# Blanking a scatter region: thirty-two block transfers spread over the attention slots, or eight single-tile transfers placed by a fetched row

## The chip, the core and the metric

The kernel runs on one core of a Trainium2 chip. The metric is the device time in microseconds of one execution, as the median of repeated runs. The core has TensorE (PE), VectorE (DVE), ScalarE (ACT), GpSimd (POOL) and SyncE (SP), each with an instruction queue of its own that runs in order, and 16 DMA engines that serve the transfers that SP, ACT and POOL issue.

## The reference

One post-norm decoder layer in float32 over 16 sequences of 128 tokens (2048 tokens, width 256):

```
x = layernorm(x + self_attention(x))            # 16 heads of 64, causal
x = layernorm(x + cross_attention(x, context))  # the mask leaves each query one key
x = layernorm(x + moe(x))

def moe(x):                                     # 8 experts, the best two per token
    shared = silu(x @ sh_up_w + sh_up_b) @ sh_down_w + sh_down_b
    scores = softmax(x @ gate_w.T)
    topk_w, topk_i = top_k(scores, 2);  topk_w /= topk_w.sum()
    h  = silu(x @ up_w[e] + up_b[e]);   ye = h @ down_w[e] + down_b[e]
    return shared + sum over the two experts of topk_w * ye
```

Because the mask of the cross attention leaves one key to each query, it comes down to a product of the context with one 256x256 matrix, which the kernel forms from the value and output weights.

## The kernel before

**The two stages.** Tokens are handled in four groups (`g`, 512 tokens each). The first stage is the self attention in 32 slots: a slot is two heads for one group, so a group takes eight slots. In slot `p` PE forms the scores of slot `p`, transposes the probabilities of slot `p - 1` and multiplies them with the values (line 724; the last of these matmuls raises `pv_done`, so `pv_done` counts finished slots 1 to 32), and in between projects the heads to come. Behind the slots of a group, in the slots of the next, follow its layer norms, the cross attention, the router's logits, the choice of two experts, and each row's place in its expert's region. The second stage runs 39 tiles of 128 gathered rows through their experts, in a software pipeline of transposing, up, silu, transposing, down.

**The scatter and the gather.** `xg_dram` is a scratch array in DRAM: eight regions (one per expert) of 2176 rows of 258 floats, and one blank tile of 128 rows behind them. POOL scatters each group's rows with eight indirect DMAs (`send`, line 519; `sent[g]` counts them): a row goes to its expert's region at its rank there. SP gathers tiles of 128 consecutive rows (line 399) for PE. The first 17 tiles (`EARLY`) come from full blocks of groups 0 to 2; the other 22 need the counts of all groups. The last tile of an expert is only partly filled, so the 128 rows behind an expert's last row have to hold a blank row (zeros, and an id that is not used).

**How the blank rows are written before.** DVE works out the first free row of each region (`pad_row`, line 1398, raising `pads_ready`). SP, when it comes to tile 17, waits for that, reads the eight rows one by one into a register and issues eight transfers of 128 rows from the constant tile `blank` (line 392), then waits for those, for the last group's sends (line 394) and for the second list of tiles (line 395) before it goes on gathering.

**Expert weights.** 18 halves of expert weights (`STAGED`, 256 KB each) go through two staging buffers `ex_raw[i % 2]`. SP issues load `i` as soon as POOL has split half `i - 2` into a high and a low part (line 333, `ex_split`). POOL's split `i` (lines 430 and 432, a cast and a subtraction) waits for load `i`, and for the attention's last use of the weights that it overwrites. POOL's queue is written out by hand (lines 553 to 578): after two splits come `x2_lo(0)`, `send(0)`, `x2_lo(1)`, splits 2 to 6, `send(1)`, splits 7 to 13, `x2_lo(2)`, splits 14 to 16, `send(2)`, split 17, `hidden_lo` of groups 0 to 2, and then the 39 `send_y` of the tiles. `x2_lo` and `hidden_lo` are the low parts of activations (two subtractions each, lines 508 and 515).

**The seam between the stages.** PE goes into the tiles after `ex_split` has reached 18 (line 903) and the first list is there. SP issues the first gather after that list (line 384; DVE writes it at line 1380) and after the sends of groups 0 to 2 have landed (line 386). PE transposes gathered tile 0 (line 845), ACT takes it (line 1064), DVE forms its low part (line 1436), and only then tile 1 is transposed. DVE has to add the last group's cross attention (line 1275) ahead of that in its queue.

Of the kernel before, what the change touches and what calls it, by code (L numbers as in the profile page):

```python
# [9 lines left out]
I32 = mybir.dt.int32  # L10
BF16 = mybir.dt.bfloat16
ALU = mybir.AluOpType
# [3 lines left out]
P = 128  # L16
SEQS, S, D = 16, 128, 256
HEADS, DH = 16, 64
TOK = SEQS * S
KT = D // P  # L20
GROUP = 512
G = TOK // GROUP
# [3 lines left out]
SLOTS = 2 * UNITS  # L26
# [3 lines left out]
NE = 8  # L30
# [15 lines left out]
XW = D + 2  # L46
ID, SECOND = D, D + 1
REGION = TOK + P
XG_ROWS = NE * REGION + P
# [5 lines left out]
STAGED = ((8, 0), (8, 1), (0, 0), (0, 1), (1, 0), (2, 0), (2, 1), (3, 0), (4, 0), (4, 1), (1, 1), (5, 0), (6, 0), (6, 1),  # L55
          (3, 1), (7, 0), (5, 1), (7, 1))
# [7 lines left out]
def decoder_program(nc, x, x_t, ctx_t_in, w_quads, w_cross, w_experts, w_gate, col_bias, row_bias, down_bias,  # L64
                    out):
    st = ExitStack()
    with st:
        def sb(name, shape, dt=F32):
            return st.enter_context(nc.sbuf_tensor(name, shape, dt))

        def sem(name):
            return st.enter_context(nc.semaphore(name))
# [30 lines left out]
        blank = sb("blank", [P, XW])  # L103
# [18 lines left out]
        ranked = sb("ranked", [P, 2, GT, NE])  # L122
        place_f = sb("place_f", [P, 2, GT])
        sel_col = sb("sel_col", [P, 2])
        pad_f = sb("pad_f", [P, NE])
        pad_base = sb("pad_base", [P, NE])
        pad_row = sb("pad_row", [P, NE], I32)
        nmr = sb("nmr", [P, G, GT])
        place = sb("place", [P, G, 2, GT], U32)
        whole = sb("whole", [P, NE + 1])  # L130
# [66 lines left out]
        def last_in_turn_slot(i):  # L197
# [28 lines left out]
        pv_done, ot_hi_ready, ot_ready = sem("pv_done"), sem("ot_hi_ready"), sem("ot_ready")  # L226

        dve_step = sem("dve_step")
        padded, pads_ready, cols_turned, cols_taken = (sem("padded"), sem("pads_ready"), sem("cols_turned"),
                                                       sem("cols_taken"))  # L230
        rows_zeroed, in_up_rows, in_rows, rows_ready = (sem("rows_zeroed"), sem("in_up_rows"), sem("in_rows"),
                                                        sem("rows_ready"))
        sel_col_ready, sel_ready = sem("sel_col_ready"), sem("sel_ready")
# [67 lines left out]
        @block.sync  # L301
        def _(sp):

            def load_part(quad, i):
                part = PARTS[i]
                b = quad % 2
                sp.dma_start(w_raw[:, b, part, :].rearrange("p a (k n) -> p a k n", k=KT),
                             w_quads[quad, :, part, :, :]).then_inc(in_raw[i][b], 16)

            def load_xt(b):  # L310
                src = x_t[:, slices(b, GROUP)].rearrange("(k p) n -> p k n", p=P)
                sp.dma_start(xt_raw[b], src).then_inc(in_xt[b], 16)

            def load_x(b):
                sp.wait_ge(xt_ready, b + 1)
                sp.dma_start(xacc[:, slices(b, GT), 0:D], x[slices(b, GROUP), :].rearrange("(t p) d -> p t d", p=P)
                             ).then_inc(in_x[b], 16)

            def load_first(part):
                sp.dma_start(w_raw[:, 0, part, :].rearrange("p (k n) -> p k n", k=KT), w_quads[0, :, part, :, :]  # L320
                             ).then_inc(in_quad[part], 16)

            def load_cross(b):
                if b > 0:
                    sp.wait_ge(wvo_step, b)
                sp.dma_start(ex_raw[:, :, :], w_cross[b]).then_inc(in_cross, 16)

            def load_expert(i):
                e, half = STAGED[i]
                if i == 0:  # L330
                    sp.wait_ge(wvo_step, G)
                elif i >= 2:
                    sp.wait_ge(ex_split, i - 1)
                sp.dma_start(ex_raw[:, i % 2, :], w_experts[half, e, :, :]).then_inc(in_ex[i % 2], 16)

            load_first(Q)
            for k in range(KT):
                sp.dma_start(xt_raw[0][:, k, :], x_t[slices(k, P), 0:GROUP]).then_inc(in_xt0[k], 16)
            load_first(K)
            load_first(V)  # L340
            load_part(1, 0)
            load_part(1, 1)
            load_part(0, 2)
            load_x(0)
            sp.wait_ge(q_split, 1)
            sp.wait_ge(k_split, 1)
            load_part(2, 0)
            load_part(1, 2)
            sp.wait_ge(v_split, 1)
            load_part(2, 1)  # L350
            load_xt(1)
            sp.wait_ge(w_split[0], 1)
            load_part(3, 0)
            sp.wait_ge(w_split[2], 1)
            load_part(2, 2)
            sp.wait_ge(w_split[1], 1)
            load_part(3, 1)
            load_xt(2)
            load_xt(3)
            sp.wait_ge(w_split[2], 2)  # L360
            load_part(3, 2)
            sp.wait_ge(in_up_rows, 16)
            load_cross(0)
            load_x(1)
            load_cross(1)
            sp.wait_ge(rows_zeroed, 1)
            for a in range(2):
                up, low = 32 * a, 64 + 32 * a
                sp.dma_start(rows_raw[up:up + 1, 0:NX * D], up_rows.rearrange("(o c) p -> o (c p)", o=1)
                             ).then_inc(in_rows, 16)  # L370
                sp.dma_start(rows_raw[up:up + 1, NX * D:(NX + 1) * D], row_bias[D:2 * D].unsqueeze(0)
                             ).then_inc(in_rows, 16)
                sp.dma_start(rows_raw[low:low + 1, 0:NX * D], down_bias.rearrange("(o e) d -> o (e d)", o=1)
                             ).then_inc(in_rows, 16)
            sp.wait_ge(blank_ready, 1)
            sp.dma_start(xg_dram[NE * REGION:XG_ROWS, :], blank[:, :]).then_inc(padded, 16)
            load_cross(2)
            load_x(2)
            load_cross(3)
            load_x(3)  # L380
            for i in range(len(STAGED)):
                load_expert(i)

            sp.wait_ge(lists_ready, 1)
            for g in range(G - 1):
                sp.wait_ge(sent[g], 16 * 2 * GT)
            for i in range(TILES):
                if i == EARLY:
                    sp.wait_ge(pads_ready, 1)
                    for e in range(NE):  # L390
                        pad = sp.value_load(pad_row[0:1, e:e + 1], min_val=0, max_val=NE * REGION - P)
                        sp.dma_start(xg_dram[bass.ds(pad, P), :], blank[:, :]).then_inc(padded, 16)
                    sp.wait_ge(padded, 16 * (NE + 1))
                    sp.wait_ge(sent[G - 1], 16 * 2 * GT)
                    sp.wait_ge(lists_ready, 2)
                row = sp.value_load(list_row[0:1, i:i + 1], min_val=0, max_val=XG_ROWS - P)
                if i >= XR:
                    sp.wait_ge(xg_ready, i - XR + 1)
                sp.dma_start(xg[:, i % XR, :], xg_dram[bass.ds(row, P), :]).then_inc(in_xg[i % XR], 16)

            for b in range(YR):
                sp.wait_ge(y_sent[b], 16 * len(range(b, TILES, YR)))
            for g in range(G):
                src = y_dram[slices(g, 2 * GROUP), :].rearrange("(t p c) d -> p t c d", p=P, c=2)
                sp.dma_start(yg[g], src).then_inc(in_y[g], 16)
            for g in range(G):
                sp.wait_ge(x3_ready, g + 1)
                dst = out[slices(g, GROUP), :].rearrange("(t p) d -> p t d", p=P)
                sp.dma_start(dst, xacc[:, slices(g, GT), 0:D]).then_inc(out_done, 16)
            sp.wait_ge(out_done, 16 * G)  # L410
# [3 lines left out]
        def _(pool):  # L414
# [45 lines left out]
            def tables():  # L460
# [2 lines left out]
                nc.gpsimd.memset(upto[:, :, :], 1.0)  # L463
                nc.gpsimd.iota(base_f[:, :], pattern=[[REGION, NE]], base=0, channel_multiplier=0,
                               allow_small_or_imprecise_dtypes=True)
                nc.gpsimd.iota(pad_base[:, :], pattern=[[REGION, NE]], base=0, channel_multiplier=0,
                               allow_small_or_imprecise_dtypes=True)
                nc.gpsimd.iota(tile_no[:, 0:EARLY], pattern=[[1, EARLY]], base=0, channel_multiplier=0,
                               allow_small_or_imprecise_dtypes=True)
                nc.gpsimd.iota(tile_no[:, EARLY:TILES], pattern=[[1, LATER]], base=0, channel_multiplier=0,  # L470
# [48 lines left out]
            def send(g, part=slice(0, 2 * GT)):  # L519
                if g == 0:  # L520
                    pool.wait_ge(id_ready, 1)
                pool.wait_ge(place_ready, g + 1)
                for c in range(part.start, part.stop):
                    i, j = divmod(c, GT)
                    pool.indirect_dma_start(xg_dram, bass.IndirectOffsetOnAxis(ap=place[:, g, i, j:j + 1], axis=0),
                                            xacc[:, g * GT + j, :], None).then_inc(sent[g], 16)
# [596 lines left out]
        def _(dve):  # L1123
# [270 lines left out]
            def list_later():  # L1394

                counts = fr_bank[:, GT * NE:GT * NE + NE]
                c, a, moved = need[:, :], whole[:, 0:NE], count[:, 3, :]
                nc.vector.tensor_tensor(pad_row[:, :], counts, pad_base[:, :], ALU.add).then_inc(pads_ready, 1)
                yield from tiles_in(counts, P / 2 - 0.5, c)
                at = issue(nc.vector.tensor_tensor(c, c, a, ALU.subtract))  # L1400
                yield
# [205 lines left out]
```

## Time and profile before

| | us |
|---|---|
| median of 3 runs | 536.37 |
| lowest, highest | 533.64, 537.53 |
| profiled execution | 531.94 |
| its span, first to last instruction | 530.2 |
| PE busy, DVE busy | 453.8, 335.1 |
| ACT busy, POOL busy | 272.8, 179.1 |

The profiled execution is one run, 4.43 us below the median. Its span lies 1.74 us under its own time; that rest is outside the instructions. Durations below are those of this one execution. A row of a timeline gives the start, the length, the engine, the line, the operation with its tiles and, in brackets, how long the engine stood idle before it and what ended that. A row of the DMA issues ends with the time from the issue to the landing of the data.

### The profile page before, as it was taken

What the parts mean: (1) busy time and instruction counts of PE and PEld (TensorE: products, weight loads), DVE (VectorE), ACT (ScalarE), POOL (GpSimd) and SP (SyncE); (2) the same over time, 40 slices, a digit from 0 to 9 for tenths busy, and PEclk for the clock granted to TensorE, in tenths of its full rate; (3) what the DMA queues carried; (4) which work ended last, traced back from release to release, by engine and by line L of the source; (5) the groups of instructions that cost most, each with busy time, mean ns of one, the idle gap of its engine ahead of it and who ended that gap; (6) DMA issues with size and microseconds to landing.
All of it is one profiled execution on the core that took longest, in us unless ns stands there. A gap on an engine that the chain in (4) does not pass through costs nothing.

```text
span 530.2 us, 11085 instructions
## 1 busy us (share of the span) xinstructions
PE 453.8 (86%) x3599; PEld 399.1 (75%) x3599; DVE 335.1 (63%) x1381; ACT 272.8 (51%) x862; POOL 179.1 (34%) x179
## 2 busy tenths in 40 slices
PE   7999989999999999999999998666899799997000
PEld 6878878888898888898888787555899698996000
DVE  4386685557885556975556978284566346565595
ACT  3685557647667547667556757413332143433033
POOL 2994650400000320004184234751156443434000
PEclk9999999999999999999999998877999999999555
DMA  7811222201000111001032211202134422331813
GB/s 234 285 61 42 92 81 81 81 1 41 1 1 2 41 41 41 2 1 41 22 109 91 61 41 41 71 16 55 45 98 161 134 68 91 120 102 70 317 44 115
DMA packets 24414, 40.33 MB, mean 76 GB/s; under 512 B 3119, under 2 KB 13379, under 8 KB 24355
## 3 DMA queue, kind: packets, MB, share of 16 engines
q1 hardware_dynamic: 19404, 27.88, 17.0%
q0 software_dynamic: 3408, 9.34, 4.7%
q10 hardware_dynamic: 1547, 2.40, 1.5%
q8 instruction: 31, 0.51, 0.4%
q14 instruction: 24, 0.20, 0.1%
HBM read 26.98 MB, written 12.63 MB: 75 GB/s over the span
## 4 chain that ended last, share of the span: by engine, by line
PE 69%; DVE 14%; ACT 10%; DMA 3%; issue 2%; POOL 1%; SPq 0%; ACTq 0%; POOLq 0%; DVEq 0%
PE bank L261 16%; PE bank L263 14%; PE bank L262 14%; PE bank L724 5%; PE bank L686 5%; PE bank L697 4%; ACT probs L984 4%; PE bank L746 3%; DVE xacc L1548 2%; PE bank L855 2%; DVE ot_lo L1191 1%; PE bank L845 1%; PE bank L767 1%; DVE stats L1230 1%; PE bank L869 1%
## 5 line engine op out<-in xcount | busy, mean ns | idle before, releaser
L984 ACT ACTIVATE probs<-probs,negmax 128x128 f32<-128x128 f32 x256 | 99.7, 394 | 50.4 <-DVE negmax L1166 50.4
L261 PE MATMUL bank<-w_hi,ot_hi 128*128 (+1 forms) x284 | 84.3, 297 | 8.7 <-ACT qkv L955 4.8
L262 PE MATMUL bank<-w_lo,ot_hi 128*128 (+1 forms) x284 | 81.6, 287 | 0.0
L263 PE MATMUL bank<-w_hi,ot_lo 128*128 (+1 forms) x284 | 81.1, 286 | 0.0
L1166 DVE CUSTOM_DVE_ANT_0 probs<-bank,mask 128x128 f32<-128x128 f32 x256 | 61.1, 285 | 18.8 <-PE bank L686 18.7
L261 PE MATMUL bank<-xt_hi,w_hi 128*128 128x512 f32 x144 | 62.0, 430 | 5.7 <-ACT qkv L947 2.2
L261 PEld LDWEIGHTS bank<-w_hi,ot_hi 128*128 128x128 f32 x284 | 55.2, 194 | 13.0 <-ACT qkv L955 7.1
L530 POOL DMA_INDIRECT y_dram<-qkv,w_raw x39 | 37.9, 972 | 70.9 <-DVE qkv L1448 69.4
L947 ACT ACTIVATE qkv<-bank,cols 128x512 f32<-128x512 f32 x64 | 42.4, 680 | 29.0 <-PE bank L263 29.0
L263 PE MATMUL bank<-xt_hi,w_lo 128*128 128x512 f32 x144 | 57.1, 397 | 0.0
L262 PE MATMUL bank<-xt_lo,w_hi 128*128 128x512 f32 x144 | 57.1, 396 | 0.0
L263 PEld LDWEIGHTS bank<-w_hi,ot_lo 128*128 128x128 f32 x284 | 55.4, 195 | 0.0
L262 PEld LDWEIGHTS bank<-w_lo,ot_hi 128*128 128x128 f32 x284 | 55.4, 195 | 0.0
L1176 DVE TENSOR_TENSOR probs<-probs,rsum 128x512 f32<-128x512 f32 x64 | 51.7, 807 | 2.2
L508 POOL TENSOR_TENSOR xt_lo<-w_raw,xt_hi 128x512 fp32r<-128x512 f32 x8 | 10.2, 1282 | 122.5 <-ACT w_raw L1047 122.5
L1191 DVE SCALAR_TENSOR_TENSOR ot_lo<-bank,cols,ot_hi 128x512 fp32r<-128x512 f32 x32 | 24.0, 749 | 43.0 <-ACT ot_hi L996 42.3
L1071 ACT ACTIVATE qkv<-bank 128x256 f32<-128x256 f32 x39 | 15.0, 384 | 68.3 <-PE bank L263 68.3
L984 ACT ACTIVATION_READ_ACCUMULATOR probs<-probs,negmax 128x1 f32 x256 | 48.8, 191 | 0.0
L261 PE MATMUL bank<-w_hi,xt_hi 128*128 128x256 f32 x160 | 48.1, 301 | 0.0
L263 PE MATMUL bank<-w_hi,xt_lo 128*128 128x256 f32 x160 | 45.5, 284 | 0.0
L262 PE MATMUL bank<-w_lo,xt_hi 128*128 128x256 f32 x160 | 45.4, 284 | 0.0
L1436 DVE TENSOR_TENSOR ot_lo<-bank,ot_hi 128x256 fp32r<-128x256 f32 x39 | 16.5, 424 | 44.8 <-ACT ot_hi L1064 44.6
(180 smaller groups left out, 1081.6 us busy)
## 6 DMA issues: line engine op xcount, KB each, us to landing
qkv<-xg_dram SPq DMA_DIRECT2D x39, 129.0 KB, 2.2
ex_raw<-in_w_experts SPq DMA_DIRECT2D x18, 256.0 KB, 2.7
w_raw<-in_w_quads SPq DMA_DIRECT2D x10, 256.0 KB, 6.7
xacc<-in_x SPq DMA_DIRECT2D x4, 512.0 KB, 3.7
ex_raw<-in_w_cross SPq DMA_DIRECT2D x4, 512.0 KB, 3.4
w_raw<-in_ctx_t_in ACTq DMA_DIRECT2D x4, 512.0 KB, 3.6
qkv<-y_dram SPq DMA_DIRECT2D x2, 1024.0 KB, 10.8
out<-xacc SPq DMA_DIRECT2D x4, 512.0 KB, 2.9
```

The source lines that it names most:

```text
L261: pe.matmul(o, a_hi, b_hi, start=first, stop=False)
L262: pe.matmul(o, a_hi, b_lo, start=False, stop=False)
L263: return pe.matmul(o, a_lo, b_hi, start=False, stop=last)
L530: pool.indirect_dma_start(y_dram, bass.IndirectOffsetOnAxis(ap=target[:, i:i + 1], axis=0), yt[:, i % YR, :], None).then_inc(y_sent[i % YR ...
L686: mm = pe.matmul(sc_bank[h][:, slices(j, P)], qt[s.ub][rows_h, s.pp, slices(j, P)], kt[s.ub][rows_h, s.pp, slices(j, P)], start=True, stop ...
L697: mm = pe.transpose(tr_bank[h][:, slices(j, P)], probs[:, 1 - s.par, h, slices(j, P)], ident[:, :])
L724: mm = pe.matmul(pv_bank[slices(h, DH), slices(j, P)], vb[:, j, c:c + DH], probs_t[:, h, slices(j, P)], start=True, stop=True)
L947: nc.scalar.activation(dst, pj_bank[f % 2][:, :], ACT.Identity, bias=cols[:, b:b + 1]).then_inc(qk_ready, 1)
L984: nc.scalar.activation(tile, tile, ACT.Exp, scale=-1.0, bias=negmax[:, s.par, h, j:j + 1], accum_out=sums[:, s.par, h, j:j + 1]).then_inc( ...
L1166: nc.vector.tensor_tensor_reduce(probs[:, s.par, h, slices(j, P)], sc_bank[h][:, slices(j, P)], mask[:, :], -SCALE, 3.0e38, ALU.add, ALU.m ...
L1176: nc.vector.tensor_tensor(tile, tile, rsum[:, h, :].unsqueeze(2).to_broadcast([P, GT, P]), ALU.mult).then_inc(probs_ready, 1)
L1191: nc.vector.scalar_tensor_tensor(out=ot_lo[:, s.pp, :], in0=pv_bank[:, :], scalar=v_bias(s), in1=ot_hi[:, s.pp, :].bitcast(F32), op0=ALU.a ...
```

## The change

The eight fetched-row transfers, `pad_row` with its two helpers, and the waits on them are taken out. In their place the whole region array is blanked ahead of the scatters. `fill(f)` for `f` from 0 to 31 writes 512 rows of one expert's region (the rows of group `g = f // 8` in expert `e = f % 8`) from `blank`, each row of the constant tile repeated four times: 512 rows of 1032 bytes, 0.53 MB. `fill(32)` writes the last 128 rows of all eight regions (1.06 MB) and the blank tile behind them. Fill `f` is issued by SP when `pv_done` has reached `3 + f`, and the last ones when it has reached 32. POOL waits ahead of `send(g)` for the eight fills of group `g`, and SP ahead of tile 17 for the last ten.

The weight loads are on the same queue and are written in between: loads 0 and 1 go ahead of all fills, load 2 behind fill 22, loads 3 and 4 behind fill 23, and so on by the expression in the diff, up to load 17 behind fill 32. Each of them still waits for its own `ex_split` too.

```diff
--- before.py
+++ after.py
@@ -122,9 +122,6 @@
         ranked = sb("ranked", [P, 2, GT, NE])
         place_f = sb("place_f", [P, 2, GT])
         sel_col = sb("sel_col", [P, 2])
-        pad_f = sb("pad_f", [P, NE])
-        pad_base = sb("pad_base", [P, NE])
-        pad_row = sb("pad_row", [P, NE], I32)
         nmr = sb("nmr", [P, G, GT])
         place = sb("place", [P, G, 2, GT], U32)
         whole = sb("whole", [P, NE + 1])
@@ -226,8 +223,8 @@
         pv_done, ot_hi_ready, ot_ready = sem("pv_done"), sem("ot_hi_ready"), sem("ot_ready")
 
         dve_step = sem("dve_step")
-        padded, pads_ready, cols_turned, cols_taken = (sem("padded"), sem("pads_ready"), sem("cols_turned"),
-                                                       sem("cols_taken"))
+        filled = [sem(f"filled{g}") for g in range(G)]
+        cols_turned, cols_taken = sem("cols_turned"), sem("cols_taken")
         rows_zeroed, in_up_rows, in_rows, rows_ready = (sem("rows_zeroed"), sem("in_up_rows"), sem("in_rows"),
                                                         sem("rows_ready"))
         sel_col_ready, sel_ready = sem("sel_col_ready"), sem("sel_ready")
@@ -332,6 +329,19 @@
                 elif i >= 2:
                     sp.wait_ge(ex_split, i - 1)
                 sp.dma_start(ex_raw[:, i % 2, :], w_experts[half, e, :, :]).then_inc(in_ex[i % 2], 16)
+
+            def fill(f):
+                g, e = divmod(f, NE)
+                if g == G:
+                    dst = xg_dram[0:NE * REGION, :].rearrange("(e r) d -> e r d", e=NE)[:, TOK:REGION, :]
+                    sp.dma_start(dst.rearrange("e p d -> p e d"), blank[:, :].unsqueeze(1).to_broadcast([P, NE, XW])
+                                 ).then_inc(filled[G - 1], 16)
+                    sp.dma_start(xg_dram[NE * REGION:XG_ROWS, :], blank[:, :]).then_inc(filled[G - 1], 16)
+                else:
+                    row = e * REGION + g * GROUP
+                    dst = xg_dram[row:row + GROUP, :].rearrange("(p b) d -> p b d", p=P)
+                    sp.dma_start(dst, blank[:, :].unsqueeze(1).to_broadcast([P, GROUP // P, XW])
+                                 ).then_inc(filled[g], 16)
 
             load_first(Q)
             for k in range(KT):
@@ -373,12 +383,20 @@
                 sp.dma_start(rows_raw[low:low + 1, 0:NX * D], down_bias.rearrange("(o e) d -> o (e d)", o=1)
                              ).then_inc(in_rows, 16)
             sp.wait_ge(blank_ready, 1)
-            sp.dma_start(xg_dram[NE * REGION:XG_ROWS, :], blank[:, :]).then_inc(padded, 16)
             load_cross(2)
             load_x(2)
             load_cross(3)
             load_x(3)
-            for i in range(len(STAGED)):
+            load_expert(0)
+            load_expert(1)
+            ahead = 2
+            for f in range(G * NE + 1):
+                sp.wait_ge(pv_done, min(3 + f, SLOTS))
+                fill(f)
+                while ahead < len(STAGED) and f >= 21 and ahead < 2 + 3 * (f - 21) // 2:
+                    load_expert(ahead)
+                    ahead += 1
+            for i in range(ahead, len(STAGED)):
                 load_expert(i)
 
             sp.wait_ge(lists_ready, 1)
@@ -386,11 +404,7 @@
                 sp.wait_ge(sent[g], 16 * 2 * GT)
             for i in range(TILES):
                 if i == EARLY:
-                    sp.wait_ge(pads_ready, 1)
-                    for e in range(NE):
-                        pad = sp.value_load(pad_row[0:1, e:e + 1], min_val=0, max_val=NE * REGION - P)
-                        sp.dma_start(xg_dram[bass.ds(pad, P), :], blank[:, :]).then_inc(padded, 16)
-                    sp.wait_ge(padded, 16 * (NE + 1))
+                    sp.wait_ge(filled[G - 1], 16 * (NE + 2))
                     sp.wait_ge(sent[G - 1], 16 * 2 * GT)
                     sp.wait_ge(lists_ready, 2)
                 row = sp.value_load(list_row[0:1, i:i + 1], min_val=0, max_val=XG_ROWS - P)
@@ -462,8 +476,6 @@
                 nc.gpsimd.memset(before_b[:, :], 1.0)
                 nc.gpsimd.memset(upto[:, :, :], 1.0)
                 nc.gpsimd.iota(base_f[:, :], pattern=[[REGION, NE]], base=0, channel_multiplier=0,
-                               allow_small_or_imprecise_dtypes=True)
-                nc.gpsimd.iota(pad_base[:, :], pattern=[[REGION, NE]], base=0, channel_multiplier=0,
                                allow_small_or_imprecise_dtypes=True)
                 nc.gpsimd.iota(tile_no[:, 0:EARLY], pattern=[[1, EARLY]], base=0, channel_multiplier=0,
                                allow_small_or_imprecise_dtypes=True)
@@ -520,6 +532,7 @@
                 if g == 0:
                     pool.wait_ge(id_ready, 1)
                 pool.wait_ge(place_ready, g + 1)
+                pool.wait_ge(filled[g], 16 * NE)
                 for c in range(part.start, part.stop):
                     i, j = divmod(c, GT)
                     pool.indirect_dma_start(xg_dram, bass.IndirectOffsetOnAxis(ap=place[:, g, i, j:j + 1], axis=0),
@@ -1395,7 +1408,6 @@
 
                 counts = fr_bank[:, GT * NE:GT * NE + NE]
                 c, a, moved = need[:, :], whole[:, 0:NE], count[:, 3, :]
-                nc.vector.tensor_tensor(pad_row[:, :], counts, pad_base[:, :], ALU.add).then_inc(pads_ready, 1)
                 yield from tiles_in(counts, P / 2 - 0.5, c)
                 at = issue(nc.vector.tensor_tensor(c, c, a, ALU.subtract))
                 yield
```

## Rows read from the trace of the kernel before

**Rows 1.** waits of SP's queue: line, releaser: us in total, times, longest.

```profile
SPq L334 <- POOL w_lo L432: 232.1, 16, 147.8
...
SPq L386 <- DMA xg_dram<-xacc,place: 19.0, 1, 19.0
...
SPq L395 <- DMA xg_dram<-xacc,place: 5.5, 1, 5.5
```

**Rows 2.** timeline of PE: start us, us, engine, line, operation.

```profile
273.00 1.09 PE L724 MATMUL bank<-probs_t,qkv 128*64 128x128 f32 x16
...
334.46 1.09 PE L724 MATMUL bank<-probs_t,qkv 128*64 128x128 f32 x16 [0.79 <-ACT probs_t L989]
```

**Rows 3.** timeline of POOL: start us, us, engine, line, operation.

```profile
244.84 0.61 POOL L430 CAST w_hi<-ex_raw 128x512 fp32r<-128x512 f32 x1 [2.46 <-PE bank L263]
...
334.62 1.00 POOL L525 DMA_INDIRECT xg_dram<-xacc,place  x1 [0.47 <-DVE place L1326]
...
343.52 0.96 POOL L525 DMA_INDIRECT xg_dram<-xacc,place  x1 [0.30 <-issue]
...
346.47 0.61 POOL L430 CAST w_hi<-ex_raw 128x512 fp32r<-128x512 f32 x1 [1.99 <-PE bank L263]
...
348.41 2.50 POOL L515 TENSOR_TENSOR xt_lo<-qkv,xt_hi 128x512 fp32r<-128x512 f32 x2
...
380.97 1.11 POOL L530 DMA_INDIRECT y_dram<-qkv,w_raw  x1 [15.97 <-DVE qkv L1448]
```

**Rows 4.** DMA issues, 88.5 to 89.1 us: KB, us to landing.

```profile
xacc<-in_x SPq DMA_DIRECT2D x1, 512.0 KB, 3.8
ex_raw<-in_w_experts SPq DMA_DIRECT2D x1, 256.0 KB, 4.0
```

**Rows 5.** DMA issues between 96 and 98 us.

```profile
ex_raw<-in_w_experts SPq DMA_DIRECT2D x1, 256.0 KB, 2.7
```

**Rows 6.** DMA issues, whole run: KB each, median us to landing.

```profile
qkv<-xg_dram SPq DMA_DIRECT2D x39, 129.0 KB, 2.2
...
out<-xacc SPq DMA_DIRECT2D x4, 512.0 KB, 2.9
...
xg_dram<-blank SPq DMA_DIRECT2D x9, 129.0 KB, 2.5
...
xg_dram<-xacc,place POOLq DMA_INDIRECT x32, 2.6
```

**Rows 7.** SP's queue, 225 to 450 us: start, us to last issue's end.

```profile
356.41 46.18 SPq L399 DMA_DIRECT2D qkv<-xg_dram  x17
...
403.58 9.69 SPq L392 DMA_DIRECT2D xg_dram<-blank  x8
...
419.50 29.36 SPq L399 DMA_DIRECT2D qkv<-xg_dram  x12
```

**Rows 8.** timeline of PE, the transposes of the first two tiles.

```profile
362.99 0.38 PE L845 MATMUL bank<-ident,qkv 128*128 128x128 f32 x2
...
367.01 0.66 PE L845 MATMUL bank<-ident,qkv 128*128 128x128 f32 x2 [3.64 <-DVE ot_lo L1436]
```

**Rows 9.** timeline of DVE: start us, us, engine, line, operation.

```profile
289.33 1.28 DVE L1239 TENSOR_SCALAR var_eps<-mv 128x4 f32<-128x4 f32 x1
...
349.75 1.19 DVE L1242 TENSOR_SCALAR rstd<-var_eps 128x4 int32<-128x4 int32 x1
...
355.24 0.18 DVE L1380 SCALAR_TENSOR_TENSOR list_row<-w_raw,tile_base 128x17 int32<-128x17 f32 x1
...
363.89 2.19 DVE L1275 TENSOR_TENSOR xacc<-xacc,w_raw 128x1024 f32<-128x1024 f32 x1 [6.50 <-ACT w_raw L1036]
...
380.80 1.38 DVE L1261 TENSOR_SCALAR xacc<-xacc,mv,rstd 128x256 f32<-128x256 f32 x4
```

**Rows 10.** two attention slots: length, busy us by engine.

```profile
204.04:213.34 9.30, 9.25 (x83) 8.09 (x82) 5.39 (x33) 6.35 (x22) 0.00 (x0) 1.00 0.18 59
...
283.95:294.26 10.31, 9.25 (x84) 8.08 (x83) 6.42 (x32) 6.46 (x22) 3.72 (x4) 1.00 0.33 102
```

## The prediction

> **What bounds the kernel now.** I read the page's busy shares first: PE leads with 453.8 of 530.2 us, so in most of the span only what holds PE up counts. Then I followed the chain of waits through the seam between attention and expert tiles, and from it back into the queues that feed the seam: SP's waits, POOL's timeline, the DMA issues, and last DVE's timeline beside POOL's.
>
> The waits of SP's queue [rows 1] show three things. Line 334, the expert loads, waits 232.1 us for POOL: the loads are early and stand ready long before POOL wants them. Line 386 waits for group 2's sends, and line 395 is held at tile 17 by a scatter, the last group's, not by a blank transfer.
>
> The seam is short of slack. POOL finishes split 16 and starts `send(2)` at 334.62, its eighth instruction starts at 343.52, and a send lands 2.6 us after its issue [rows 3, 6]: by about 346 the rows are in place. What then holds the first gather is the list, written at 355.24 for 0.18 us; the gather goes out at 356.41, one microsecond after it, and lands 2.2 us later, at 358.6 [rows 6, 7, 9]. PE transposes tile 0 at 362.99 and tile 1 at 367.01, the latter held by DVE, whose 2.19 us addition began at 363.89 [rows 8, 9]. So `send(2)` can land some 9 us later before the gather feels it, and the gather 4.4 us later before tile 0 does.
>
> **The change, part by part.**
>
> *Removed: the eight fetched-row transfers.* SP spends 9.69 us on them from 403.58 on, so the last is issued by 413.3 and, at 2.5 us to land, done by about 416 [rows 6, 7]. The gather behind them went out at 419.50 [rows 7], after a 5.5 us wait that the last sends ended [rows 1]. They were covered by those sends, which stay. Gain 0; if their bytes slowed the sends it could be at most the roughly 3 us between 416 and 419.5, and I take 0 because the wait is named after the scatter. `pad_row` is one small DVE operation of the size of the 0.18 us one [rows 9], overlapped with its neighbours: 0 to -0.2, taken as -0.1. The POOL iota goes long before the stage that matters.
>
> *Added: 33 fills.* The nearest transfer is the output's, 512 KB from SBUF to DRAM in 1 KB rows: 2.9 us [rows 6]. Most fills have a slot of 9.3 to 10.3 us [rows 10] to pass in, so the bytes are hidden; POOL's waits on `filled[g]` are met slots ahead of each `send`, and the tail's transfers have 60 us before tile 17. The first fills go at once, since their slots are over; they follow loads 0 and 1 on the queue. Cost 0, with the cover being those idle DMA engines.
>
> *Moved: the expert loads, behind the fills and `pv_done`.* This is the term that counts. Load 2 now waits for slot 25, whose last matmuls start at 273.00 and end at 274.1 [rows 2]; POOL's split 2 ran at 244.84 [rows 3]. POOL's queue runs in order, so `send(1)`, splits 3 to 17, `x2_lo(2)`, `send(2)` and the `hidden_lo` of three groups stand behind it. Up to slot 32 POOL keeps the pace of one or two splits a slot, with `send(1)` between, and splits 12 to 17 are still to do when slot 32 ends at 334.46 + 1.09 = 335.6 [rows 2]. From there:
>
> - Fill 29 and load 12 are issued within 0.5 us. A load right behind a 512 KB transfer took 4.0 us to land against 2.7 us alone [rows 4, 5]. Load 12 is there at 335.6 + 0.5 + 4.0 = 340.1.
> - A split takes 1.94 us (346.47 to 348.41) [rows 3]. Splits 12 and 13: 344.0. `x2_lo(2)`, two subtractions, 2.5 us [rows 3]: 346.5. Splits 14 and 15: 350.4.
> - Load 16 needs split 14's buffer (348.4) and lands 2.7 us later, 351.1; split 16 ends at 353.0.
> - `send(2)`: 8.9 us from the first to the last start (334.62 to 343.52), then 2.6 us to land: 364.5 [rows 3, 6].
> - The gather goes out 1.0 us later and lands after 2.2 us: 367.7. The list is long there.
> - From tile 0's transposes to tile 1's there is one ACT copy and one DVE subtraction, some 1.6 us in sum as an estimate from 0.38 us for the transposes [rows 8] and operations of like length behind them. Tile 1 is transposed at 369.3 instead of 367.01 [rows 8]: **+2.3 us**.
>
> Split 17, behind the last send (361.9 + 0.96), ends at 364.8, before the gather lands, and the three `hidden_lo` (2.5 us each [rows 3]) end near 372, before the first `send_y`, which ran at 380.97 [rows 3]; `x2_lo(2)` at 346.5 is ahead of its reader. Bounds of the term: if the fills delayed no load it would shrink by 1.3 us, to +1.0; if a fill occupied the engines twice as long as the output's transfer, loads 12, 15 and the splits behind them would each slip, by 2 to 3 us in all, to +5. Handovers that I counted as nothing sit on a chain of some fifteen steps, so I take +2.5. What PE does behind tile 1 shifts as a whole, for its next waits hang on the same DVE and ACT queues.
>
> *Moved with it: POOL's splits against DVE.* A 128x4 operation on DVE took 1.28 us at 289.33, and another 1.19 us at 349.75, where its like takes 0.18 [rows 9]; each ended with a POOL subtraction of splits or `hidden_lo`. The slot in which the first fell was 1.0 us longer than the same slot of the group before, with PE's 9.25 us unchanged [rows 10]. By my count two splits now meet the four Newton steps of slot 27 (289.5 to 293.4) and four fall into slot 31 (321 to 330), where before two did. I take **+1.5 us**, bounds 0 (as many meetings as before, elsewhere) and +4 (four more of about 1.0 us). The meetings at 349 to 353, with `hidden_lo`, go away, but the gather is later than what they would free.
>
> The sum is 2.5 + 1.5 - 0.1 = +3.9 us. Against the profile's own time that is 531.94 + 3.9 = 535.8; the median of the three runs lies 4.43 us higher, so I forecast 536.37 + 3.9 = **540.3 us**, slower by 0.7%.
>
> **A rule against the change.** At 380.80 DVE ran 1.38 us of two-operand scaling beside a `send_y` that took 1.11 us instead of 0.96 [rows 3, 9]: a cost of about 0.15 us. The Trainium skill, SBUF — State Buffer, section "Who interferes with whom", has DVE operations in a two-port mode lock GpSimd out of the port pair for their whole length, and with it the writing of descriptors; by that rule `send(2)`, which now runs beside the first layer norm's scaling of the last group, would wait for it in full. That is rival four.
>
> **The rivals.**
>
> 1. *Hidden after all* (chance 0.20): POOL works its queue off during the slots faster than I count, because a load and its split pair up better, and the gather lands by 365. For it: DMA engines are idle in most slots. Against: loads 12 to 17 can't start before slot 32 ends. The time is +0 to +1.5: 536.4 to 538.
> 2. *Not slower but faster* (0.05): moving `hidden_lo` out of 349 to 353 frees DVE from four held operations, about 1.0 us each, and its addition at 363.89 from another 1.0 (2.19 us for one held by the last `hidden_lo`) [rows 9]. PE would come to tile 1 some 4.6 us earlier, 531.8. It decides only if the gather lands before about 361, that is if the chain above is 7 us shorter than worked out; nothing in the rows is that much off.
> 3. *The fills crowd the loads* (0.17): each fill holds the queue twice as long, and the splits meet DVE four times more. +5 and +4: up to 545.4, with 543 as its middle.
> 4. *Sends held by DVE* (0.03): `send(2)` loses the 1.38 us of four scalings [rows 9], +1.4 on the forecast: 541.7.
>
> **How the numbers follow.** The forecast has 0.55; its own terms spread over 537.5 to 543.5. For this kernel 1%, 5.4 us, is about what a measurement can tell from no change: 531.0 and 541.7 are the marks. Of the forecast's 0.55 I put 0.35 below 541.7 and 0.20 above; rival 1 is all within; rival 3 all above; rival 4 half and half; rival 2 mostly within, 0.02 beyond. Faster 0.03, same 0.59, slower 0.38. The range reaches down to the low bounds of both terms (537.4) less some 2 us for the scatter of the runs (533.64 to 537.53), and up to rival 3's end: 535.5 to 546.
>
> **What would show it.** Right: `send(2)` starts near 353 and the first gather goes out near 365.5; PE stands idle from 363 to the gather's landing; the gather of tile 17 still waits for the last sends and not for fills; small DVE operations of 1.2 us in slots 27 and 31. Wrong: a first gather that goes out before 361; fills that land in more than 4 us; a tile 17 that moves forward against tile 16; or a longer PE wait inside the slots before slot 22, where only fills are new.

## The result, and the profile after

| | changed kernel | kernel before, same chip |
|---|---|---|
| median, us | 541.83 | 534.83 |
| lowest, highest | 540.67, 544.43 | 533.09, 540.09 |
| profiled execution | 542.50 | 531.94 |

The ratio is 1.0129, 95% interval 1.0095 to 1.0162: the change makes the kernel slower by 7.0 us, where 3.9 us had been forecast. The absolute time lies in the forecast's range, but its likeliest verdict, within 1%, did not come about. Executions of a kernel fall into a fast and a slow state: ratios here take the fast ones alone, medians take all.

The two profiled executions lie 10.6 us apart, more than the medians. Of that, 2.4 to 2.5 us are there by slot 5 and stay constant to slot 26, while 22 fills go by: the first input took 7.13 us to land instead of 6.07 and the first projections ran at a lower granted clock (0.69 from 5 to 15 us, against 1.00), ahead of any fill. The kernel before, profiled once more in experiment 5, comes almost as late to slot 26 (286.20, against 283.95 and here 286.46), so that part need not be the change's. Another 1.5 us lies in slot 31, to which the experiments come back. Nearly all the rest lies in the seam. From slot 32's last matmuls (338.61 here, 334.46 before) to the transposes of tile 1 the kernel before takes 32.55 us [rows 2, 8], the changed one 38.33. From there to the end it is 163.9 against 163.2.

PE's timeline of the changed kernel (start us, us, engine, line, operation, idle time before and what ended it) at tiles 0 and 1:

```profile
374.55 0.66 PE L858 MATMUL bank<-ident,qkv 128*128 128x128 f32 x2 [10.29 <-DMA qkv<-xg_dram]
...
376.94 0.66 PE L858 MATMUL bank<-ident,qkv 128*128 128x128 f32 x2 [1.73 <-DVE ot_lo L1448]
```

PE stands idle for 10.29 us, and what ends that is the gather: before, the gather was there 4.4 us ahead of PE. What held the gather is in SP's waits of the changed kernel (line, releaser: us in total, times, longest), and in the start of its first gathers:

```profile
SPq L343 <- PE bank L737: 215.5, 26, 11.1
...
SPq L331 <- POOL w_lo L446: 16.4, 8, 4.6
SPq L409 <- DMA xg_dram<-xacc,place: 15.6, 1, 15.6
SPq L404 <- DMA xg_dram<-xacc,place: 14.9, 1, 14.9
```

```profile
372.21 76.86 SPq L413 DMA_DIRECT2D qkv<-xg_dram  x25
```

SP's long wait has changed its place. The loads used to wait 232.1 us for POOL [rows 1]; now the fills wait 215.5 us for the slots' matmuls, and the loads stand behind them. Line 404 is the wait for `send(2)` ahead of the first gather. Line 409, ahead of tile 17, is still ended by a scatter, so taking the eight fetched-row transfers out gave nothing that this wait shows; experiment 1 comes back to it.

POOL's timeline of the changed kernel, from split 12 to the last send of group 2:

```profile
345.09 0.61 POOL L444 CAST w_hi<-ex_raw 128x512 fp32r<-128x512 f32 x1 [3.57 <-DMA ex_raw<-in_w_experts]
...
348.93 2.54 POOL L520 TENSOR_TENSOR xt_lo<-w_raw,xt_hi 128x512 fp32r<-128x512 f32 x2
...
356.49 0.78 POOL L444 CAST w_hi<-ex_raw 128x512 fp32r<-128x512 f32 x1 [1.18 <-DMA ex_raw<-in_w_experts]
357.34 1.26 POOL L446 TENSOR_TENSOR w_lo<-ex_raw,w_hi 128x512 fp32r<-128x512 f32 x1
358.76 1.01 POOL L538 DMA_INDIRECT xg_dram<-xacc,place  x1 [0.15 <-issue]
...
365.13 1.93 POOL L538 DMA_INDIRECT xg_dram<-xacc,place  x1 [0.30 <-issue]
...
368.63 0.96 POOL L538 DMA_INDIRECT xg_dram<-xacc,place  x1 [0.30 <-issue]
```

`send(2)` used to start 0.16 us after slot 32's last matmuls began (334.62 against 334.46); now it starts 20.15 us after them, because splits 11 to 16 stand ahead of it, and three of them (11, at 339.54 after 4.48 us, 12 and 16) wait for loads. One send takes 1.93 us instead of 0.96.

The DMA issues of the changed kernel (KB each, median us from issue to landing) show what became slower:

```profile
xg_dram<-blank SPq DMA_DIRECT2D x32, 516.0 KB, 5.0
...
ex_raw<-in_w_experts SPq DMA_DIRECT2D x18, 256.0 KB, 4.5
```

A fill lands in 5.0 us, not in the 2.9 us of the output's transfer of like size, and a load in 4.5 instead of 2.7 [rows 5, 6].

### The profile page after: what moved, and what is told of

Same layout as the page of the kernel before. It is cut to its first block, busy times and chain, and to the rows that moved or that the text cites. A ratio compares the mean times of both kernels' runs of the same rounds, so it can differ in the third digit from the quotient of the medians.

```text
span 540.8 us, 11073 instructions
## 1 busy us (share of the span) xinstructions
PE 457.1 (85%) x3599; PEld 400.8 (74%) x3599; DVE 339.4 (63%) x1380; ACT 273.4 (51%) x862; POOL 179.5 (33%) x178
## 4 chain that ended last, share of the span: by engine, by line
PE 66%; DVE 13%; ACT 8%; DMA 6%; POOL 3%; issue 3%; SPq 0%; ACTq 0%; POOLq 0%; DVEq 0%
PE bank L258 15%; PE bank L259 13%; PE bank L260 13%; PE bank L737 5%; PE bank L699 5%; PE bank L710 4%; ACT probs L997 3%; DVE xacc L1560 2%; DMA ex_raw<-in_w_experts 2%; PE bank L759 2%; PE bank L868 2%; PE bank L858 1%; PE bank L780 1%; DMA xacc<-in_x_t 1%; PE bank L882 1%
## 5 line engine op out<-in xcount | busy, mean ns | idle before, releaser
L258 PE MATMUL bank<-xt_hi,w_hi 128*128 128x512 f32 x144 | 63.8, 443 | 8.7 <-DVE xt_lo L1150 3.6
L259 PE MATMUL bank<-xt_lo,w_hi 128*128 128x512 f32 x144 | 58.7, 408 | 0.0
L260 PE MATMUL bank<-xt_hi,w_lo 128*128 128x512 f32 x144 | 58.6, 407 | 0.0
```

The source lines that it names most:

```text
L258: pe.matmul(o, a_hi, b_hi, start=first, stop=False)
L259: pe.matmul(o, a_hi, b_lo, start=False, stop=False)
L260: return pe.matmul(o, a_lo, b_hi, start=False, stop=last)
```

## The experiments

**Theory A:** the loss is the pacing. The loads go out so late that splits 12 to 17, and `send(2)` behind them, slip past slot 32. **Rival B:** the fills' traffic costs, wherever it stands. **Theory C:** part of the loss is GpSimd's `hidden_lo` holding DVE at tile 0.

**1. Fills early, loads unpaced** (`e1_fills_early`): two fills a slot from slot 8, loads 2 and 3 behind fill 4, and the other loads behind all fills, held by `ex_split` alone.

```diff
-            ahead = 2
             for f in range(G * NE + 1):
-                sp.wait_ge(pv_done, min(3 + f, SLOTS))
+                sp.wait_ge(pv_done, 3 + f if f < 5 else 8 + (f - 5) // 2)
                 fill(f)
-                while ahead < len(STAGED) and f >= 21 and ahead < 2 + 3 * (f - 21) // 2:
-                    load_expert(ahead)
-                    ahead += 1
-            for i in range(ahead, len(STAGED)):
+                if f == 4:
+                    load_expert(2)
+                    load_expert(3)
+            for i in range(4, len(STAGED)):
                 load_expert(i)
```

> All 33 fills kept, but two per slot from slot 8 on, so that the last is issued by slot 21; loads 2 and 3 go behind fill 4, loads 4 to 17 behind all fills and so wait for their staging buffers alone, as in the kernel before. Theory A (the loads' tie to the late slots makes POOL's queue late; the bytes are free): the time of the kernel before within 0.4% (ratio 0.996 to 1.004), slot 32 to the transposes of tile 1 at about 32.5 us again. Rival B (the 18 MB themselves slow the other transfers or the slots): at least 4 us slower than before still, with slots 8 to 21 longer than before. If the eight fetched-row transfers had cost anything, this kernel would be faster than before by that, at most 3 us.

Measured: 534.16 us, ratio 1.001 (0.9984 to 1.0037), seam 32.68. The same 33 fills, with a median landing of 6.5 us, cost nothing that can be measured: from slot 8 to slot 24 it is 159.7 us in this kernel and in the one before. The removal of the fetched-row transfers gains nothing either: from tile 1 to the end it is 163.2 us in both, too. POOL's first send of group 2, against slot 32's matmuls at 337.70:

```profile
337.86 1.01 POOL L537 DMA_INDIRECT xg_dram<-xacc,place  x1 [0.46 <-DVE place L1338]
```

It is 0.16 us behind them, as before. Rival B falls as far as the bytes alone go.

**2. Loads paced, no fills** (`e2_loads_late_no_fills`): the kernel before with the changed kernel's loop around the loads.

```diff
-            for i in range(len(STAGED)):
-                load_expert(i)
+            load_expert(0)
+            load_expert(1)
+            ahead = 2
+            for f in range(G * NE + 1):
+                sp.wait_ge(pv_done, min(3 + f, SLOTS))
+                while ahead < len(STAGED) and f >= 21 and ahead < 2 + 3 * (f - 21) // 2:
+                    load_expert(ahead)
+                    ahead += 1
```

> The kernel before, with the eight fetched-row transfers and without any fill, but with its expert loads tied to the slots exactly as in the changed kernel. Theory A: most of the loss is there, plus 4.5 to 6.5 us (ratio 1.008 to 1.012), the way from slot 32 to tile 1's transposes some 36 to 37.5 us against 32.6 before and 38.3 after; what is missing against the changed kernel is the queueing behind fills, about 1 us a load. Rival B: no loss, ratio 0.997 to 1.003.

Measured: 536.77 us, ratio 1.0055 (1.0018 to 1.0091), seam 34.32. Pacing alone costs 2.9 us, less than expected. The send starts 16.8 us after slot 32's matmuls instead of 20.15, and a load lands in 2.6 us. So 3.3 us of the send's delay belongs to the fills after all, though not to their bytes wherever they stand.

**3. Each load ahead of its fill** (`e3_load_before_fill`): the changed kernel with `fill(f)` moved behind the loop that issues the loads.

```diff
                 sp.wait_ge(pv_done, min(3 + f, SLOTS))
-                fill(f)
                 while ahead < len(STAGED) and f >= 21 and ahead < 2 + 3 * (f - 21) // 2:
                     load_expert(ahead)
                     ahead += 1
+                fill(f)
```

> The changed kernel with the order of one slot turned round: the loads go ahead of the fill that shares their wait. Theory A with the fill's queueing as a term of its own: loads land in about 3 us instead of 4.5, the way from slot 32 to tile 1 shrinks by 1 to 1.5 us to about 37, the time is 1 to 2 us below the changed kernel (ratio to before about 1.010). Rival (pacing alone, queueing hidden by POOL's own work): the same as the changed kernel, ratio 1.013.

Measured: 536.57 us, ratio 1.0069 (1.004 to 1.0099), seam 34.59. Same bytes, same waits, only the order of two issues on one queue. Its DMA issues:

```profile
xg_dram<-blank SPq DMA_DIRECT2D x32, 516.0 KB, 5.0
...
ex_raw<-in_w_experts SPq DMA_DIRECT2D x18, 256.0 KB, 2.9
```

A load ahead of the fill lands in 2.9 us, behind it in 4.5. The send starts 17.0 us after slot 32's matmuls, within 0.2 us of the kernel with no fills at all. This separates the two parts: 2.0 us of the seam (34.59 against 32.55) is the pacing, and the other 3.7 us is what comes of loads standing in the queue behind fills; 3.2 us of these are already in the start of the send (20.15 against 16.96). That second part is larger than the 1 to 1.5 us expected. By its ratio this kernel is 3.7 us (2.1 to 5.3) above the kernel before, so how the loss divides between the two parts is known only roughly. Nor do the runs tell a wait in the queue from a sharing of the DMA engines.

**4. `hidden_lo` later** (`e4_hidden_later`): the changed kernel with the subtractions of groups 1 and 2 moved among the sends of the tiles.

```diff
             hidden_lo(0)
-            hidden_lo(1)
-            hidden_lo(2)
             for i in range(TILES):
                 send_y(i)
+                if i in (3, 4):
+                    hidden_lo(i - 2)
```

> The changed kernel with the low parts of the hidden layer of groups 1 and 2 moved in POOL's queue from ahead of the first send of results to behind the fourth and fifth. Theory C (in the seam POOL's subtractions hold two small DVE operations that tile 0 needs, about 1.7 us): the way from slot 32 to tile 1 shrinks by 1.5 to 2 us to about 36.5, the time is 1.5 to 2 us below the changed kernel, ratio about 1.009 to 1.010. Rival (those operations wait for something else, or the time is given back in the tiles): no change, ratio 1.013.

Measured: 544.17 us, ratio 1.0127 (1.0061 to 1.0193), from four runs of 538.26 to 548.15: no gain that they show. The seam of the profile did get shorter, 36.82 instead of 38.33. Of that, 0.7 us is the way from tile 0 to tile 1 (1.68 instead of 2.39); 0.9 is the train of sends (8.96 us from first to last start instead of 9.87), which the edit did not touch. But from tile 1 to the end it took 170.2 instead of 163.9 us. DVE's timeline of this kernel, beside a `hidden_lo` at 401.32 to 403.81:

```profile
400.69 3.15 DVE L1446 TENSOR_TENSOR w_raw<-w_raw,spare_row 128x1 uint32<-128x1 f32 x1
```

An operation on one column, 0.16 us elsewhere, takes 3.15, and PE waits 2.64 us for the tile's low part behind it; the granted clock of the stretch 400 to 430 is 0.83, against 1.00 in the changed kernel. In this execution (546.12 us) the hold had been moved, not removed.

**5. The kernel before once more** (`b1_before_again`).

> The kernel before, unchanged, profiled once more. In the profile of before on which the forecast rests, slot 31 took 9.56 us at a granted clock of 0.82; in the changed kernel and in the four experiments so far it took 11.1 us at 0.69. Theory A: that is the clock of one execution and nothing of the kernel's, so slot 31 takes about 11.1 us here too and the stretch from slot 26 to slot 32 about 52 us. Rival: the kernel before has a faster slot 31 of its own (9.6 us, the stretch 50.5 us), and every variant with fills or paced loads loses 1.5 us there. Seam from slot 32's last matmuls to tile 1: 32.6 us by both.

Measured: 534.23 us. Seam 32.48. Slot 31 took 9.56 us again, so theory A of this run falls. The windows of this kernel (us, then busy time and count by engine, granted clock, DMA share, GB/s) for slots 27 to 30 and slot 31:

```profile
286.20:321.50 35.30, 33.21 (x295) 28.63 (x295) 27.87 (x116) 22.30 (x72) 12.57 (x13) 1.00 0.21 61
321.50:331.06 9.56, 8.07 (x69) 7.58 (x69) 7.30 (x52) 7.18 (x29) 5.24 (x5) 0.82 0.16 44
```

And of the changed kernel:

```profile
286.46:322.00 35.54, 33.50 (x295) 28.54 (x295) 29.33 (x116) 22.06 (x72) 12.51 (x13) 1.00 0.45 132
322.00:333.08 11.08, 9.58 (x69) 8.94 (x69) 8.00 (x53) 7.58 (x31) 9.30 (x10) 0.69 0.48 153
```

In slots 27 to 30 the fills and splits cost 0.24 us. In slot 31 PE's 69 matmuls take 9.58 us instead of 8.07 at a lower granted clock. The fills are not the reason: experiment 7 below, whose instructions are the same as before's in these slots, shows the same slow slot.

```profile
320.73:331.88 11.15, 9.66 (x69) 9.07 (x69) 6.84 (x51) 6.53 (x26) 5.24 (x5) 0.69 0.18 49
```

The slot takes 11.08 to 11.15 us in the profiles of all eight changed variants and 9.56 in both of the kernel before. What makes the clock fall earlier there stays open. Whether it is a loss in the medians stays open too: experiments 1 and 6 have the slow slot in their profiles and stand at 1.001 and 1.0001, but 1.5 us is 0.3% and lies inside both intervals.

**6. Loads four slots earlier** (`e5_loads_four_earlier`): the changed kernel with one number altered, in two places.

```diff
-                while ahead < len(STAGED) and f >= 21 and ahead < 2 + 3 * (f - 21) // 2:
+                while ahead < len(STAGED) and f >= 17 and ahead < 2 + 3 * (f - 17) // 2:
```

> The changed kernel with one number altered in two places: the paced loads start at fill 17 instead of fill 21, so each goes out four slots earlier, still behind a fill. Theory A (the loss is that the last splits, and behind them the send of group 2, wait at the seam for loads that come late): with the loads four slots ahead of their need the send starts within 1 us of slot 32's end as before, the seam is back at 32.5 to 33.5 us and the time within 0.4% of before (534 to 536 us). Rival B (loads behind fills cost wherever they stand, by queueing or by crowding): the loads still take 4.5 us and more, the send starts 10 us or more behind slot 32, the seam is over 35 us and the time 538 us or more.

Measured: 534.52 us, ratio 1.0001 (0.9967 to 1.0034). POOL's last split ahead of the send, the send, the DMA issues of fills and loads, and PE's tile 1 (slot 32's matmuls at 336.67):

```profile
334.40 0.61 POOL L444 CAST w_hi<-ex_raw 128x512 fp32r<-128x512 f32 x1 [6.61 <-PE bank L260]
...
336.83 1.01 POOL L538 DMA_INDIRECT xg_dram<-xacc,place  x1 [0.47 <-DVE place L1339]
```

```profile
xg_dram<-blank SPq DMA_DIRECT2D x32, 516.0 KB, 4.7
...
ex_raw<-in_w_experts SPq DMA_DIRECT2D x18, 256.0 KB, 4.3
```

```profile
369.14 0.66 PE L858 MATMUL bank<-ident,qkv 128*128 128x128 f32 x2 [3.63 <-DVE ot_lo L1448]
```

The loads are as slow as in the changed kernel, 4.3 us behind a fill, and it doesn't matter: the split waits for PE again and no longer for a load, the send starts 0.16 us behind slot 32's matmuls, the seam is 32.47 us, and all 7 us are back. The whole loss of the change hangs on where the loads stand relative to the slots.

**7. `hidden_lo` held until the lists are out** (`e6_hold_hidden`): the kernel before with two waits on GpSimd.

```diff
+            pool.wait_ge(lists_ready, 1)
             hidden_lo(0)
             hidden_lo(1)
+            pool.wait_ge(xg_ready, 1)
             hidden_lo(2)
```

> The kernel before with two waits for GpSimd: hidden_lo(0) and hidden_lo(1) wait until the first lists are written, hidden_lo(2) until tile 0's low half is written; nothing else changes. Theory C (GpSimd's subtractions hold VectorE's small operations at 349 to 353 us, four of them at 0.70 to 1.19 us instead of 0.15, and the addition at 363.89 at 2.19 us instead of 1.2): the four operations fall to 0.15 to 0.2 us each, the wait of TensorE for the count falls from 4.4 us to about 1.3, the seam is 3 to 4 us shorter (28.5 to 29.5 us) and the time 530 to 531.5 us, ratio 0.992 to 0.995. Rival (what is taken away is given back when the subtractions run later, beside the normalisation or the tiles): seam within 1 us of 32.6 or the tiles longer by as much as the seam is shorter, ratio 0.998 to 1.002.

Measured: 527.70 us, ratio 0.9872 (0.9823 to 0.9921). DVE's timeline, where the kernel before has a first root step of 0.70 us, the next at 1.19 us, and the 2.19 us addition [rows 9]:

```profile
351.34 0.17 DVE L1241 TENSOR_SCALAR var_eps<-mv 128x4 f32<-128x4 f32 x1
...
351.55 0.17 DVE L1244 TENSOR_SCALAR rstd<-var_eps 128x4 int32<-128x4 int32 x1
...
356.92 3.19 DVE L1263 TENSOR_SCALAR xacc<-xacc,mv,rstd 128x256 f32<-128x256 f32 x4
...
360.15 1.23 DVE L1277 TENSOR_TENSOR xacc<-xacc,w_raw 128x1024 f32<-128x1024 f32 x1
```

PE's waits in the seam and its tile 1:

```profile
PE bank L847 <- DVE ot_lo L1438: 2.8, 1, 2.8
...
PE bank L746 <- DVE count L1379: 0.8, 1, 0.8
```

```profile
362.31 0.41 PE L847 MATMUL bank<-ident,qkv 128*128 128x128 f32 x2 [2.79 <-DVE ot_lo L1438]
```

PE's wait for the count is 0.8 us, against 4.4 in the kernel before, and the granted clock of 350 to 362 us is 1.00, against 0.72 in the kernel before, where PE had stood idle for 4.43 us up to 353.60. The subtractions still hold DVE, but elsewhere: the four scalings beside `hidden_lo(1)` take 3.19 us instead of 1.38 [rows 9], and tile 1 comes early all the same. The seam is 24.05 us, 8.4 shorter, where 3 to 4 had been expected. 1.5 us of that is a faster start: the layer norm's statistics begin 11.2 us after slot 32's matmuls instead of 12.7. Such starts vary from 11.2 to 13.6 us between the profiles, with the two waits and without, so this part isn't the edit's. From those statistics to tile 1 it is 12.82 us against 19.84.

**8. Fills early, `hidden_lo` held** (`e7_fills_early_hold`): experiments 1 and 7 together.

> The changed kernel with its fills two per slot from slot 8, the loads behind them unpaced, and the same two waits for GpSimd. Fills in this place cost 0.1% at most (ratio 1.001 measured), so theory C gives the same as for the kernel before with the waits: seam 28.5 to 29.5 us, ratio 0.993 to 0.996. Rival (the two edits meet, tile 17's gather still waits for the sends and gives the gain back): ratio 0.999 or more.

Measured: 527.40 us, ratio 0.983 (0.9773 to 0.9886), seam 26.38, and 12.81 us from the statistics to tile 1, the same as in experiment 7. By their ratios experiments 7 and 8 are 6.8 and 9.1 us faster than the kernel before, and so than the changed one too; their intervals overlap, so the runs don't tell them apart. In the profile of this one the tiles took 166.7 us to the end against 163.2; its times run from 524.36 to 532.75.

## Why the prediction was right and where it was wrong

*Removed transfers, 0 us:* right. Tile 17 still waits for the sends, and experiments 1 and 6 have them removed at 1.001 and 1.0001.

*Added fills, 0 us for their bytes in the slots:* right in the slots (constant difference from slot 5 to 26), but the row taken for their length was wrong. The output's 512 KB landed in 2.9 us [rows 6]; a fill lands in 5.0. The sign that the prediction named, "fills that land in more than 4 us", did show.

*Loads moved behind fills, +2.5 us in the seam:* the mechanism was right, step by step, and its size was off: +5.8 us. Counted from slot 32's end (339.70 after), the send was to start at 17.4 and started at 19.06. The mis-sized term is the load right behind a fill, priced from 512 KB of input ahead of a load at 1.3 us extra [rows 4, 5]; with the fills taken away or put behind the loads the send starts at 15.7 and 15.9, so all its fills cost the send 3.2 to 3.3 us. Most of it is load 12: split 12, which waits for it, started 5.4 us after slot 32's end, and 2.6 and 2.7 us after it in those two experiments, a difference of 2.7 to 2.8. (Split 11 too was still to do near slot 32's end, but it was done before load 12 came.) Two smaller terms were missing. The train of sends took 9.87 us from first to last start instead of 8.90; and from tile 0 to tile 1 it took 2.39 us instead of the estimated 1.6 (1.68 in experiment 4), because `hidden_lo`, now at 371.5 to 378.9, holds DVE there:

```profile
374.41 0.83 DVE L1443 SCALAR_TENSOR_TENSOR w_raw<-qkv,tile_e 128x1 f32<-128x1 f32 x1 [8.18 <-DMA qkv<-xg_dram]
375.27 1.19 DVE L1446 TENSOR_TENSOR w_raw<-w_raw,spare_row 128x1 uint32<-128x1 f32 x1
```

In the kernel before, the same two:

```profile
366.11 0.22 DVE L1431 SCALAR_TENSOR_TENSOR w_raw<-qkv,tile_e 128x1 f32<-128x1 f32 x1
366.37 0.16 DVE L1434 TENSOR_TENSOR w_raw<-w_raw,spare_row 128x1 uint32<-128x1 f32 x1
```

1.7 + 1.0 + 0.8 us, with 0.1 between gather and tile 0, is, to 0.1 us, the 3.5 us by which the chain was short.

*POOL's splits against DVE, +1.5 us in the slots:* the meetings came, the cost did not. Slots 27 to 30 took 35.54 us against 35.28 and 35.30. DVE was held where the prediction had put it, in slot 27, and behind it in slot 28:

```profile
294.11 1.24 DVE L1266 SCALAR_TENSOR_TENSOR rstd<-root_sq,rstd 128x4 f32<-128x4 f32 x1
...
296.55 1.77 DVE L1189 TENSOR_TENSOR probs<-probs,rsum 128x512 f32<-128x512 f32 x1
```

The second takes 0.69 us in the kernel before. Slot 28 took 10.92 us instead of 8.98, but the meetings of the kernel before, at 289.33 [rows 9] and 308.66, were gone, and slots 27 and 29 gave back 0.76 and 0.92. That is the term's lower bound, as many meetings as before, elsewhere. In the slow slot 31 an operation was held too (1.13 us at 331.56 instead of 0.19), but the slot is as long, 11.15 us, in experiment 7, where its like is not: there it is the clock.

*Rival 1 (hidden)* is what the change becomes with the loads four slots earlier. *Rival 3 (the fills hold the queue twice as long)* happened in its first half: its seam term was +5, measured +5.8; its second half, +4 on DVE, did not. *Rival 2 (faster without `hidden_lo` beside the roots)*: its condition, a gather before 361, was not met by the change (it went out at 372.21), but experiments 7 and 8 meet the condition by another edit and show the gain, 6.8 and 9.1 us where 4.6 had been priced. *Rival 4 (sends held by DVE)*: a send was held, but not by the operation named. The scaling and the addition of the changed kernel on DVE:

```profile
359.31 1.52 DVE L1274 TENSOR_SCALAR xacc<-xacc,mv,rstd 128x256 f32<-128x256 f32 x4
...
365.00 1.23 DVE L1288 TENSOR_TENSOR xacc<-xacc,w_raw 128x1024 f32<-128x1024 f32 x1 [4.17 <-ACT w_raw L1049]
```

The send at 360.08 beside the scaling took its usual 0.96 us; the one at 365.13 beside the addition of two inputs took 1.93. The Trainium skill, SBUF — State Buffer, section "Who interferes with whom", has a VectorE instruction with two SBUF inputs contend with a GpSimd instruction that reads SBUF. The send takes its rows and their places from SBUF, and the trace agrees at this place, at 0.97 us. The lock by a two-port operation, on which rival 4 was built, is not seen beside these four scalings.

In the profiles 5.8 us of seam, 0.7 us in the tiles and 0.2 in slots 27 to 30 make 6.7 us, beside the 7.0 of the medians (5.1 to 8.7 by the ratio's interval); with slot 31's 1.5 it would be 8.2, which the interval holds as well.

That the absolute time came out so near the forecast is in part luck. The forecast stands on the median of three runs, 536.37; ten runs gave 534.83, and from there the same +3.9 would have been 538.7. And the +1.5 us of the slots, which did not come, stood in for part of the 3.5 us that the seam's chain lacked.

## What to carry to other kernels

When transfers are added to a queue that feeds a later stage, ask first what stands behind them in that queue and how early it was before; here 17 MB of extra writes cost nothing, and loads issued four slots too late cost 7 us. A wait of hundreds of us on a load queue (SP for POOL) need not be waste to be filled: here it was the lead that kept the last load off the path, and four slots of it were enough (experiment 6). And an engine's small operations that take a microsecond where their likes take 0.16 are worth a look at what runs beside them: two waits on GpSimd gave 6.8 and 9.1 us, about what the change cost.

## What the runs showed of the hardware

- A store of 512 rows of 1032 bytes, each source row repeated four times, landed in 5.0 us at the median of the changed kernel (4.7 to 6.5 in the experiments), one of 512 KB in 1 KB rows in 2.9 us [rows 6]. Whether the row length, the repeated source or what else was on the DMA engines makes the difference was not tried.
- The 18 loads of 256 KB landed in 4.3 to 4.8 us at the median where most were issued behind such a store on the same queue (the changed kernel and experiments 4 and 6), in 2.9 where they were issued ahead of the slot's store, in 2.6 without stores beside them.
- A scatter of group 2 issued by GpSimd beside DVE's addition of two inputs ended about 0.83 us after the addition did, in all four kernels where one began during it: 1.93 us in the changed kernel, 1.25 in experiment 2, 1.35 in experiment 3 and 1.01 in experiment 4, instead of 0.96. One that had begun before the addition took its 0.96.
- A DVE operation on one column took up to 3.15 us beside GpSimd's two subtractions of two inputs each (experiment 4), 0.16 without them.
